# Two-pass graph attention kernel: the scatters of messages and of pass two's sums get a bound on the index

### What is the reference?

```python
K, Q, V = (typed_linear(x, W, b, node_type) for (W, b) in ((Wk, bk), (Wq, bq), (Wv, bv)))
att,   v   = edge_msgs(K[row], Q[col], V[row], e1, e2)
att_i, v_i = edge_msgs(K[col], Q[row], V[col], e2, e1)
att   = seg_softmax(att, col, n)
att_i = seg_softmax(att_i, row, n)
res   = concatenate([(v   * att[:, :, None]).reshape(-1, H * DK), e0], axis=1)
res_i = concatenate([(v_i * att_i[:, :, None]).reshape(-1, H * DK), e0], axis=1)
agg = segment_sum(res, col, num_segments=n) + segment_sum(res_i, row, num_segments=n)
```

### What was edited?

Each of the two scatters gets a bound: `SLOTS - 1` for messages, `2 * KROWS - 1` for the sums of pass two. A row whose index lies above the bound is not written, and that is no error. Indices, buffers, waits and the number of indirect DMAs are as before; the gathers (L1525) and the scatter of records (L630) have no bound. Spare rows stay allocated and get no more writes.

```diff
@@ -1531,7 +1531,8 @@
                     at = rec_of(t)[:, :, :].bitcast(I32)
                     for j in range(W):
                         pool.indirect_dma_start(out=msg_d, out_offset=bass.IndirectOffsetOnAxis(ap=at[:, j, 5:6], axis=0),
-                                                in_=stg[t % 4][:, j, :], in_offset=None).then_inc(s_sent[t % 4], 16)
+                                                in_=stg[t % 4][:, j, :], in_offset=None,
+                                                bounds_check=SLOTS - 1, oob_is_err=False).then_inc(s_sent[t % 4], 16)
 
             steps(step)
             for u in range(4):
@@ -1783,7 +1784,8 @@
                 u = t % OUTS
                 pool.wait_ge(s_ev, t + 1)
                 pool.indirect_dma_start(out=part_d, out_offset=bass.IndirectOffsetOnAxis(ap=spot[:, t:t + 1], axis=0),
-                                        in_=wout[u][:, :], in_offset=None).then_inc(s_st[u], 16)
+                                        in_=wout[u][:, :], in_offset=None,
+                                        bounds_check=DIRS * KROWS - 1, oob_is_err=False).then_inc(s_st[u], 16)
             for u in range(OUTS):
                 pool.wait_ge(s_st[u], 16 * len(range(u, T1, OUTS)))
```

### What does the profiler show before the change?

One profiled execution on the slowest core, in us unless ns is written; L12 is line 12 of the kernel. 1 busy time (PEld: TensorE's weight loads), 2 busy tenths in 40 slices (PEclk: granted clock), 3 DMA queues, 4 the chain that ended last, 5 costly groups with the idle time before them and its releaser, 6 DMA issues. The chain is left out here.

```text
span 4994.3 us, 61275 instructions
## 1 busy us (share of the span) xinstructions
PE 3230.5 (65%) x16744; PEld 2267.7 (45%) x16744; DVE 3610.2 (72%) x7926; ACT 2122.6 (42%) x4476; POOL 3246.7 (65%) x3131
## 2 busy tenths in 40 slices
PE   6636676668255566666656666666655999575794
PEld 4423344334134344444444444444444777354793
DVE  7788888877267787787878777777775777566425
ACT  7735555532045455554555555555551222113132
POOL 0287777777767777777777777777775555233352
PEclk9857777768667766666666666666667999786897
DMA  6349999910277766666666666666687999457475
GB/s 170 119 126 277 278 289 278 283 32 11 66 221 219 205 190 188 198 196 202 209 188 183 187 189 190 185 187 189 187 181 237 320 317 321 144 175 246 153 246 170
DMA packets 585982, 992.73 MB, mean 199 GB/s; under 512 B 140696, under 2 KB 381017, under 8 KB 585630
## 3 DMA queue, kind: packets, MB, share of 16 engines
q0 software_dynamic: 151824, 411.87, 27.8%
q1 hardware_dynamic: 333844, 325.84, 23.1%
q10 hardware_dynamic: 99977, 251.09, 16.3%
HBM read 612.82 MB, written 375.69 MB: 198 GB/s over the span
## 5 line engine op out<-in xcount | busy, mean ns | idle before, releaser
L630 POOL DMA_INDIRECT records<-stage,pos x806 | 864.8, 1073 | 451.4 <-issue 245.1
L1533 POOL DMA_INDIRECT messages<-stg_a,rec_a x904 | 929.3, 1028 | 275.5 <-issue 247.5
L1525 POOL DMA_INDIRECT kv_a<-kvq_rows,rec_a x904 | 901.8, 998 | 287.6 <-issue 275.2
L1683 PE MATMUL psA_a<-pay_a,oh_a 128*128 128x260 f32 (+1 forms) x1808 | 849.7, 650 | 0.6 <-ACT wout_a L1554 0.6
L1683 PEld LDWEIGHTS psA_a<-pay_a,oh_a 128*128 128x128 f32 x1808 | 562.6, 326 | 139.4 <-issue 1.3
L1625 DVE TENSOR_TENSOR prod_a<-kv_a,q1s_a 128x896 f32<-128x896 f32 x226 | 247.4, 1095 | 453.7 <-ACT kv_a L1577 451.4
L1676 PE MATMUL small_a<-ident,top_a 5*128 5x5 f32 x226 | 59.0, 261 | 672.1 <-DVE top_a L1654 672.1
L1577 ACT ACTIVATE kv_a<-fr_a 128x128 f32<-128x128 f32 x226 | 69.8, 309 | 827.3 <-DMA kv_a<-kvq_rows,rec_a 827.3
L1785 POOL DMA_INDIRECT part_rows<-wout_b,spot x226 | 262.0, 1159 | 244.2 <-ACT wout_b L1811 210.5
L1163 PE MATMUL psE<-notyet,identb 128*128 128x512 bf16 x496 | 188.6, 424 | 319.1 <-ACT rings L680 305.8
L1676 PEld LDWEIGHTS small_a<-ident,top_a 5*128 5x128 f32 x226 | 39.2, 174 | 718.8 <-DVE top_a L1654 718.8
(11 more groups left out here) (504 smaller groups left out, 8484.3 us busy)
## 6 DMA issues: line engine op xcount, KB each, us to landing
messages<-zimg ACTq DMA_DIRECT2D x56, 2080.0 KB
msg_b<-messages ACTq DMA_DIRECT2D x56, 2080.0 KB, 11.4
win_a<-kvq_rows SPq DMA_DIRECT2D x226, 236.0 KB, 4.2
WA<-in_L_ffn_w_dram SPq DMA_DIRECT2D x66, 512.0 KB
part_rows<-wout_a SPq DMA_DIRECT2D x226, 132.5 KB, 2.5
rings<-lo_keys SPq DMA_DIRECT2D x124, 208.0 KB
kv_a<-kvq_rows,rec_a POOLq DMA_INDIRECT x904, 4.3
messages<-stg_a,rec_a POOLq DMA_INDIRECT x904, 2.9
```

The lines of the kernel that those rows point to most:

```text
L630: pool.indirect_dma_start(out=rec_d, out_offset=bass.IndirectOffsetOnAxis(ap=pos1[:, t:t + 1], axis=0), in_=stage[:, t, :], in_offset=None ...
L1525: pool.indirect_dma_start(out=kv[u][:, j, :], out_offset=None, in_=kvq_d, in_offset=bass.IndirectOffsetOnAxis(ap=at[:, j, 4:5], axis=0)).t ...
L1533: pool.indirect_dma_start(out=msg_d, out_offset=bass.IndirectOffsetOnAxis(ap=at[:, j, 5:6], axis=0), in_=stg[t % 4][:, j, :], in_offset=No ...
L1683: mm = nc.tensor.matmul(psA[:, 0:n], oh[t % 2][:, :], pay[t % 2][:, j, 0:n], start=j == 0, stop=j == W - 1)
```

### How long did it take before?

| what | value |
|---|---|
| time, median of 3 runs | 4995.8 us (4995.3 to 5005.87) |
| the profiled execution | 4996.22 us, span 4994.3 us |
| PE busy | 3230.5 us (65%) |
| DVE busy | 3610.2 us (72%) |
| ACT busy | 2122.6 us (42%) |
| POOL busy | 3246.7 us (65%) |
| DMA | 992.73 MB, mean 199 GB/s |
| software queue q0 (the indirect DMAs) | 151824 packets, 411.87 MB, 27.8% of 16 engines |

### What did the forecast say?

The prediction took pass one as bound by GpSimd's issue and pass two nearly by TensorE, beside DMA. It summed 4996 + 5 (bounded scatters) - 27 (TensorE idle) to about 4974 us, range 4945 to 5060.

### Faster or slower?

New time over old: 1.0023, so close to no change.

With both bounds the kernel takes 5010.18 us (median of 19 runs, 5001.03 to 5019.38) against 4996.23 us before (median of 20 runs, 4991.72 to 5007.21): ratio 1.0023, 95% interval 1.0016 to 1.003. It is slower by a little over 0.2%. The profiled execution of after spans 5010.9 us, against 4994.3.

What follows compares the result with a forecast made beforehand.

Steps and rivals of the forecast that it cites:

- GpSimd sets the pace of pass one: Pass one: issuing its 1808 indirect DMAs, busy time and issue together, fills 2354 us of a stage of about 2380 us.
- fewer written rows buy nothing there: Pass one: writing 11% fewer message rows (12,587 of 115,712) gains nothing, as no transfer sets the pace.
- a bound is all but free, 5 ns each: Pass one's 904 bounded scatters: building the transfer costs GpSimd the same or slightly more, 5 us in all.
- The rival that the prediction named: Pass one: register instruction or index tests cost GpSimd 100 ns per scatter, 90 us, total 5059 us; slower had chance 0.30.
- pass two gains because ScalarE's wait for landing stores held back its loads: Pass two: ScalarE waits 271.9 us for stores, delaying message loads; dropping 88% of stores lets loads issue early.
- nearly all of TensorE's idle time would go, 27 us: Pass two: most of TensorE's idle time, about 32 us over 471 us, goes; 27 us counted as gain.
- 15% by the prediction: Pass two: 15% of DMA traffic goes but buys no more, since the rest is TensorE's own work.

### Why was the prediction wrong?

The prediction was 4974 us, 0.4% faster, and the kernel came out 0.3% slower by the medians, 5010.18 us against 4996.23.

**Main cause.** Pass one is bound by GpSimd's issue of indirect DMAs, and a scatter with a bound takes GpSimd 27 ns longer, at the least as at the median (956 to 983 ns, 975 to 1002 ns). Pass one has 904 of them: 24 us. Together with some 6 us of long spans, told below, the scatters of the profiled execution took 30.6 us more and pass one 29.7 us more. Pass two gave back 13.2 us, and 29.7 - 13.2 = 16.5 is nearly the whole of the 16.6 us between the two spans. With the bound in pass one alone the kernel took 22.8 us more (5026.23 against 5003.42 us), with the bound in pass two alone 6.9 us less (4989.51 against 4996.4).

**That GpSimd sets the pace of pass one: right.** Over eight kernels the length of the pass followed the busy time of the 1808 indirect DMAs within 0.3 us, over a range of 83 us. With bounds on the gathers as well those DMAs took 82.4 us more and the pass 82.7. The prediction also said that fewer written rows buy nothing there. With a bound that no row passes, least and median of the scatter were the same as with the bound that drops 11%; that kernel took 39 us more than before against 23 with the rows dropped, but a kernel that drops them and keeps the bound in a register took 40 more, so the difference does not go with the rows.

**That a bound is all but free, 5 ns each: the step that failed.** It was taken without a row, as the profile before had no bounded instruction. Measured were 27 ns at the median and 34 in the mean. On the engine that bounds a stage of 1808 such instructions, the guess was the largest open term, and yet the sum carried it as 5 us; the scatters took 30.6 us more. With 30 in its place the sum would have been 4999 us and no gain. The rival that the prediction named, 100 ns at each scatter for an added register instruction or a test of each index, was right in its place and too large by three. Of its two forms the register move is ruled out: it is there, 29 ns in GpSimd's queue, but it hid behind the running instruction (idle time ahead of the scatters 275.5 us before and after), and with the bound in a register set once the scatter stayed at 1006 ns. What remains is GpSimd's own work on the instruction. At the least it does not depend on how many rows lie above the bound: 983 ns against 956 in pass one with a bound that no row passes, and 982 against 954 in pass two, where 88% lie above it. (The median of pass two's scatters went from 961 to 1342 ns, but with no bound and the loads on SyncE it was 1464, so that rise is not the bound's alone.) Whether the 27 ns are one fixed step or 128 tests, no run here parts. The Trainium skill, Perfetto Trace Analysis, section DMA Instruction — SWDGE (GPSIMD), says that the profile ends such an instruction when the last descriptor has been written, not when the data has moved. The trace agrees as far as it goes: messages land 2.8 us after issue at the median, while the instruction's span is 1.0 us. The 27 ns therefore belong to the issue and not to the transfer.

**That pass two gains because ScalarE's wait for landing stores held back its loads: right in the steady part.** The wait fell from 271.9 to 26.5 us in 410 us of pass two, VectorE's wait for loads from 36.9 to 0. With no bound, but the loads issued by SyncE, TensorE was busy 337.9 us of 350 instead of 324.3, the same as with the bound, though all stores were still written and the DMA engines were 95% busy. The whole kernel did not get faster by it (4997.7 us against 4996.4).

**That nearly all of TensorE's idle time would go, 27 us: mis-sized by two.** Pass two took 13.2 us less in the profiled execution, and with the bound in pass two alone the kernel took 6.9 us less by the medians. TensorE was idle 33 us of 474 in pass two before, and 19 of 460 after, with the same 441 us of work. (The prediction scaled 29.5 us of idle time in 410 us to 32 for the pass of 471 us; by that rule it is 34. The traffic that leaves the pass, 15% by the prediction, was 27.0 MB of about 144, or 19%.) Of the 14.6 us that stay ahead of the sums in 410 us, the profile puts 5.5 down to ScalarE's copies, 5.3 to issue and 3.8 to VectorE. The prediction took the whole idle time as the price of one cause; once the messages came in time, other waits ended last there.

### What carries over to other kernels?

An option on an instruction that the bounding engine issues hundreds of times has to be priced per instruction before anything that it saves elsewhere: 27 ns at each of 904 scatters outweighed 40 MB of stores here. The same bound on the 226 scatters of pass two alone made the kernel faster (0.9985, interval 0.9975 to 0.9995), because there GpSimd stands idle 207.6 us, 181.9 of them until a copy of ScalarE is done; a change to two stages is best judged and kept stage by stage. Where an engine's stream holds both waits for stores and the issue of loads, moving the loads to an idle queue took the wait off the path in the steady part without saving a byte; here the whole kernel gained nothing that could be measured, so such a move has to be judged by the total as well.

### What did the runs show of the hardware beyond that?

**A dropped row still makes its packets.** The software queue counts 151824 packets on both pages, 411.87 MB before and 371.80 MB after. Four rows make a packet, and in the trace's list of packets a dropped row counts 4 bytes. Before, pass one's scatters make 28,928 packets of 4,160 bytes; with the bound in pass one alone 22,317 of them are left, beside 4,619 of 3,124 bytes (three rows and a dropped one) and 1,992 of 16 bytes (four dropped), 12,587 dropped rows in all. That took 13.0 MB off, the bound in pass two alone 27.0. In pass two scatters with 88% of their rows dropped land in 5.8 us at the median, against 6.8 before.

**The bound costs a gather about twice what it costs a scatter,** 57 ns at the median against 27, and 52 against 27 at the least.

**Some issues of GpSimd take up to 2.2 us, beside VectorE's product.** Of the 1808 indirect DMAs of pass one 98 lasted over 1.2 us before, 66 us above the median of their kind in all; in the other kernels it was 102 to 127 of them and 62 to 87 us. This is the larger part of why pass one's lengths with a bound on the scatters spread from 2400.5 to 2430.9 us at nearly the same median (1002 to 1006 ns). The 24.4 us of the bound and the change in long issues make 20.8, 30.4, 44.0 and 45.0 us for the four such kernels, where those DMAs took 19.8, 29.8, 44.5 and 50.0 us more. It is also why the pass could be 10 us longer in one run with its code unchanged (76.5 us of long issues instead of 66.0). Why one kernel has more of them than another is not known. From the timeline of before: start and duration in us, two issues on GpSimd and VectorE's two instructions beside them.

```profile
2411.59 0.96 POOL L1525 DMA_INDIRECT kv_a<-kvq_rows,rec_a  x1 [0.30 <-issue]
2412.72 1.09 DVE L1625 TENSOR_TENSOR prod_a<-kv_a,q1s_a 128x896 f32<-128x896 f32 x1 [6.50 <-ACT kv_a L1577]
2412.85 1.77 POOL L1525 DMA_INDIRECT kv_a<-kvq_rows,rec_a  x1 [0.30 <-issue]
2413.84 1.08 DVE L1627 TENSOR_REDUCE att_a<-prod_a 128x16 f32<-128x896 f32 x1
```

The second issue starts 0.13 us into the product, with 0.96 us of it to go, and takes 0.81 us longer than the first. Between 1500 and 3690 us of before 148 issues began inside this product. Their mean excess over the median was 0.16 us for those with 0.2 to 0.4 us of it left, 0.38 us with 0.4 to 0.6 left, 0.57 with 0.6 to 0.8 and 0.78 with 0.8 to 1.0; together the 148 took 53 us more. Of the 1342 issues that began inside neither this product nor VectorE's other long one of two SBUF tiles (L1637) 8 were over 1.2 us long. The Trainium skill, SBUF — State Buffer, section Who interferes with whom, says that a VectorE instruction with two SBUF inputs contends with a GpSimd instruction that reads SBUF, and that the port pair that they share is locked exclusively. The pattern of an issue that waits out the rest of the product agrees, and this product reads two SBUF tiles. The same section reports that `tensor_tensor`, which is what this product is, was not seen to stall a DMA; in this trace issues that begin inside it are longer by up to 0.8 us, and here the trace decides. No kernel was run that takes the product's second input elsewhere, so the cause is a reading of the trace and not shown by an experiment.
